# Attention scores as plain fp32 matmuls on four row groups, with q and k kept unsplit

**Profiler page.** One profiled execution on the slowest core, in us unless ns is written; L12 is line 12 of the kernel. 1 busy time (PEld: TensorE's weight loads), 2 busy tenths in 40 slices (PEclk: granted clock), 3 DMA queues, 4 the chain that ended last, 5 costly groups with the idle time before them and its releaser, 6 DMA issues.

```text
span 2213.8 us, 59241 instructions
## 1 busy us (share of the span) xinstructions
PE 2148.4 (97%) x19008; PEld 1896.4 (86%) x19008; DVE 1825.5 (82%) x7173; ACT 1815.9 (82%) x5774; POOL 1238.2 (56%) x909
## 2 busy tenths in 40 slices
PE   6799999999999999999999999999999999999997
PEld 5678888888888889888888888888888888888886
DVE  5788888888888888888888888888888888888863
ACT  4688888888888888889888889888889888888862
POOL 2565565565555565556566556566556566556531
PEclk8999999999999999999999999999999999999998
DMA  4111101101101101100101100101100101100000
GB/s 131 30 30 40 35 16 39 38 28 38 33 16 36 38 28 38 33 24 28 38 28 38 33 24 28 38 28 38 33 24 28 38 28 38 33 29 14 25 11 20
DMA packets 80766, 72.77 MB, mean 33 GB/s; under 512 B 3008, under 2 KB 72256, under 8 KB 80704
## 3 DMA queue, kind: packets, MB, share of 16 engines
q1 hardware_dynamic: 80704, 71.98, 10.6%
HBM read 55.20 MB, written 16.78 MB: 33 GB/s over the span
## 4 chain that ended last, share of the span: by engine, by line
PE 82%; DVE 7%; ACT 7%; issue 2%; POOL 1%; DMA 0%; DVEq 0%; SPq 0%; ACTq 0%; POOLq 0%
PE ps L402 59%; PE ps L384 9%; PE ps L371 8%; ACT pm L521 5%; PE ps L395 4%; DVE pm L698 1%; PE ps L413 1%; DVE r L798 1%; ACT acth L570 1%; ACT pt L529 1%; DVE stats L783 1%; DVE hf L751 1%; DVE x L770 0%; POOL pm L857 0%; PE ps L344 0%
## 5 line engine op out<-in xcount | busy, mean ns | idle before, releaser
L521 ACT ACTIVATE pm<-pm,nmax 128x128 f32<-128x128 f32 x2048 | 794.4, 394 | 71.9 <-DVE nmax L698 71.4
L857 POOL TENSOR_TENSOR pm<-pm,rinv 128x512 f32<-128x512 f32 x512 | 526.2, 1044 | 360.9 <-DVE rinv L713 360.9
L698 DVE CUSTOM_DVE_ANT_0 pm<-ps,m 128x128 f32<-128x128 f32 x2048 | 465.6, 283 | 22.0 <-PE ps L384 15.1
L521 ACT ACTIVATION_READ_ACCUMULATOR pm<-pm,nmax 128x1 f32 x2048 | 394.5, 193 | 0.0
L872 POOL TENSOR_TENSOR rstd<-veps,power 128x4 f32<-128x4 f32 x96 | 98.1, 1021 | 418.1 <-DVE veps L791 418.0
L384 PE MATMUL ps<-ident,pm 128*128 128x128 f32 x2048 | 299.4, 277 | 7.5 <-POOL pm L857 6.4
L402 PE MATMUL ps<-w2h,hh 128*128 128x256 f32 x1024 | 289.7, 283 | 3.2 <-DVE hl L805 3.2
L402 PE MATMUL ps<-w2h,hl 128*128 128x256 f32 x1024 | 286.9, 280 | 0.0
L402 PE MATMUL ps<-w2l,hh 128*128 128x256 f32 x1024 | 286.9, 280 | 0.0
L384 PEld LDWEIGHTS ps<-ident,pm 128*128 128x128 f32 x2048 | 236.3, 141 | 44.6 <-POOL pm L857 10.4
L805 DVE TENSOR_TENSOR hl<-ps,hh 128x512 fp32r<-128x512 f32 x256 | 173.4, 687 | 51.6 <-ACT ps L588 51.6
(11 more groups left out here) (148 smaller groups left out, 6238.9 us busy)
## 6 DMA issues: line engine op xcount, KB each, us to landing
xTr<-in_xT SPq DMA_DIRECT2D x32, 512.0 KB, 3.7
xy<-in_x SPq DMA_DIRECT2D x32, 512.0 KB, 3.9
out<-x SPq DMA_DIRECT2D x32, 512.0 KB, 2.9
m<-in_adj SPq DMA_DIRECT2D x32, 256.0 KB, 2.8
a<-in_adj SPq DMA_DIRECT2D x32, 256.0 KB, 4.2
r<-in_wo SPq DMA_DIRECT2D x2, 256.0 KB, 5.8
x<-in_w SPq DMA_DIRECT2D x1, 512.0 KB, 7.5
v<-in_w SPq DMA_DIRECT2D x1, 512.0 KB, 6.6
```

Of the source, the lines that this page charges most:

```text
L521: last = nc.scalar.activation(pm[:, g % 2, h, :], pm[:, g % 2, h, :], ACT.Exp, bias=nmax[:, g % 2, h:h + 1], scale=-1.0, accum_out=rsum[:, ...
L698: last = nc.vector.tensor_tensor_reduce(out=pm[:, g % 2, h, :], in0=src[:, j * N:(j + 1) * N], in1=m[:, g, :], scale=1.0, scalar=3e38, op0 ...
L857: tt(pm[:, g % 2, hs, :], pm[:, g % 2, hs, :], rinv[:, g % 2, hs].rearrange("p (h a) -> p h a", a=1).to_broadcast([P, HC, N]), ALU.mult).t ...
```

**Starting point.**

| | before |
|---|---|
| time, median of 3 runs | 2213.14 us (2211.17 to 2213.71) |
| the profiled execution: its time, its span | 2215.6 us, 2213.8 us |
| TensorE matmuls, busy | 2148.4 us (97%) |
| TensorE weight loads, busy | 1896.4 us (86%) |
| VectorE, busy | 1825.5 us (82%) |
| ScalarE, busy | 1815.9 us (82%) |
| GpSimd, busy | 1238.2 us (56%) |
| chain of work that ended last | PE 82%, DVE 7%, ACT 7% |
| mean granted TensorE clock | 0.986 of full speed |

**Computes.**

```python
# layer 0
q, k, v = (heads(x @ W + b) for W, b in ((Wq, bq), (Wk, bk), (Wv, bv)))   # 8 heads of 32
s = einsum("bhnd,bhmd->bhnm", q, k) / sqrt(32); s = where(adj == 0, -inf, s)
h = (softmax(s) @ v).reshape(b, n, d) @ Wo + bo
x = layernorm(h + x) * gamma + beta
# layer 1
nx = layernorm(x) * ln1_g + ln1_b
q, k, v = (heads(nx @ w + b) for w, b in ((wq, bq), (wk, bk), (wv, bv)))
s = q @ k.T / sqrt(32) + where(adj > 0, 0.1 * adj * adj, -inf)
x1 = x + (softmax(s) @ v).reshape(b, n, d) @ wo + bo
out = x1 + gelu((layernorm(x1) * ln2_g + ln2_b) @ w1 + b1) @ w2 + b2
```

**Change tried.** The scores are computed as plain fp32 matmuls: per head 32 rows, four heads abreast on the four row groups, each into a bank of its own; one call does two graphs of the block. q and k are kept once in fp32; ScalarE writes each with one biased copy, so the low parts, the padded k and their steps on VectorE and GpSimd go. A score bank now holds two heads of two graphs; masking follows that layout. Probabilities have four slots (one per graph) instead of two. The table of PSUM banks and the order of steps on each engine are new; below is the core, with TensorE's order.

```diff
-        q = [[sb(f"q{l}{p}", [P, C, T], F32R) for p in "hl"] for l in (0, 1)]
-        kp = [[sb(f"kp{l}{p}", [P, C, 2, T], F32R) for p in "hl"] for l in (0, 1)]
+        q = [sb(f"q{l}", [P, C, T]) for l in (0, 1)]
+        k = [sb(f"k{l}", [P, C, T]) for l in (0, 1)]
...
-        pm = sb("pm", [P, 2, H, N])
-        pt = sb("pt", [P, 2, H, N])
-        nmax = sb("nmax", [P, 2, H])
-        rsum = sb("rsum", [P, 2, H])
-        rinv = sb("rinv", [P, 2, H])
+        pm = sb("pm", [P, G, H, N])
+        pt = sb("pt", [P, G, H, N])
+        nmax = sb("nmax", [P, G, H])
+        rsum = sb("rsum", [P, G, H])
+        rinv = sb("rinv", [P, G, H])
...
-            def scores(l, b, g):
-                if exists(b):
-                    if isinstance(b, int) and l == 0 and b == 0 and g == 0:
+            def scores(l, b, half):
+                if exists(b):
+                    at_start = isinstance(b, int) and l == 0 and b == 0
+                    if at_start and half == 0:
                         shift_products()
-                    if g == 0:
-                        pe.wait_ge(kp_lo[l], C * (b + 1))
-                    outs = [open_job(b, f"S{l}", 2 * g + c) for c in (0, 1)]
-                    gs = slice(g * N, (g + 1) * N)
-                    for k in range(C):
-                        pair_of = slice(2 * k * N, 2 * (k + 1) * N)
-                        for t, (hq, hk) in enumerate(((0, 0), (1, 0), (0, 1))):
-                            for c in (0, 1):
-                                rows = slice(64 * c, 64 * c + 64)
-                                last = mm(outs[c][:, pair_of].rearrange("p (h n) -> p h n", h=2),
-                                          q[l][hq][rows, k, gs], kp[l][hk][rows, k, :, gs],
-                                          start=(t == 0), stop=(t == 2))
-                                if k == C - 1 and t == 2:
-                                    full(last, f"S{l}", 2 * g + c)
-                    if isinstance(b, int) and l == 0 and b == 0 and g == 0:
+                    if at_start and half == 1:
+                        pe.wait_ge(bias_step, 7)
+                    jobs = [(f"S{l}", HC * half + r) for r in range(HC)]
+                    outs = [open_job(b, *job) for job in jobs]
+                    if half == 0:
+                        taken_all(pe, b, jobs, [(f"QKV{l}", n) for n in (1, 3)])
+                    for a in (0, 1):
+                        gs = slice((2 * half + a) * N, (2 * half + a + 1) * N)
+                        for c in range(C):
+                            for r in range(HC):
+                                rows = slice(r * HD, (r + 1) * HD)
+                                at = (C * a + c) * N
+                                last = mm(outs[r][:, at:at + N], q[l][rows, c, gs], k[l][rows, c, gs],
+                                          start=True, stop=True)
+                                if a == 1 and c == C - 1:
+                                    full(last, *jobs[r])
+                    if at_start and half == 0:
                         second_products()
...
-            def qk_hi_out(l, b, n):
-                if exists(b):
-                    if l == 1 and n == 0 and isinstance(b, int) and b == 0:
+            def q_out(l, b, c):
+                if exists(b):
+                    if l == 1 and c == 0 and isinstance(b, int) and b == 0:
                         layer1_biases()
-                    src = filled(sc, b, f"QKV{l}", n)
-                    c = n % C
-                    if n < 2:
-                        nc.scalar.activation(q[l][0][:, c, :], src[:, :], ACT.Identity,
-                                             bias=nbq[:, l, c:c + 1]).then_inc(qk_hi[l], 1)
-                    else:
-                        for o in (0, 1):
-                            nc.scalar.activation(kp[l][0][:, c, o, :], src[:, :], ACT.Identity,
-                                                 bias=bkp[:, l, o, c:c + 1], scale=pair[:, o:o + 1])
-                        hf_free(f"k{l}", b, c)
-                        nc.scalar.activation(hf[:, c, :].bitcast(F32R), src[:, :], ACT.Identity,
-                                             bias=bk[:, l, c:c + 1]).then_inc(qk_hi[l], 1)
-                        if l == 0 and n == 3 and isinstance(b, int) and b == 0:
-                            split_wo()
-                            split_w2()
+                    src = filled(sc, b, f"QKV{l}", c)
+                    nc.scalar.activation(q[l][:, c, :], src[:, :], ACT.Identity,
+                                         bias=nbq[:, l, c:c + 1]).then_inc(free_of(f"QKV{l}", c), 1)
+                    if l == 0 and c == C - 1 and isinstance(b, int) and b == 0:
+                        split_wo()
+                        split_w2()
+
+            def k_out(l, b, c):
+                if exists(b):
+                    src = filled(sc, b, f"QKV{l}", C + c)
+                    nc.scalar.activation(k[l][:, c, :], src[:, :], ACT.Identity,
+                                         bias=cols[:, BK + l, c:c + 1]).then_inc(free_of(f"QKV{l}", C + c), 1)
...
-                    src = filled(dve, b, f"S{l}", 2 * g + c)
+                    jobs = [(f"S{l}", g // 2 * HC + r) for r in (2 * c, 2 * c + 1)]
+                    if g % 2 == 0:
+                        for job in jobs:
+                            filled(dve, b, *job)
                     dve.sem_inc(carried, 1)
-                    for j in range(HC):
-                        h = c * HC + j
-                        last = nc.vector.tensor_tensor_reduce(
-                            out=pm[:, g % 2, h, :], in0=src[:, j * N:(j + 1) * N],
-                            in1=m[:, g, :], scale=1.0, scalar=3e38, op0=ALU.add, op1=ALU.min,
-                            accum_out=nmax[:, g % 2, h:h + 1])
-                    last.then_inc(free_of(f"S{l}", 2 * g + c), 1)
+                    for r, job in zip((2 * c, 2 * c + 1), jobs):
+                        src = bank_of(*job)
+                        for j in range(C):
+                            h, at = place(HC * j + r), (g % 2 * C + j) * N
+                            last = nc.vector.tensor_tensor_reduce(
+                                out=pm[:, g, h, :], in0=src[:, at:at + N],
+                                in1=m[:, g, :], scale=1.0, scalar=3e38, op0=ALU.add, op1=ALU.min,
+                                accum_out=nmax[:, g, h:h + 1])
+                        if g % 2 == 1:
+                            last.then_inc(free_of(*job), 1)
+                    if g % 2 == 0:
+                        last.then_inc(masked[l], 1)
...
-            def qk_lo(l, b, n):
-                if exists(b):
-                    c = n % C
-                    src = bank_of(f"QKV{l}", n)
-                    dve.wait_ge(qk_hi[l], 4 * b + n + 1)
-                    if n < 2:
-                        nc.vector.scalar_tensor_tensor(q[l][1][:, c, :], src[:, :], nbq[:, l, c:c + 1],
-                                                       q[l][0][:, c, :].bitcast(F32), ALU.add, ALU.subtract)\
-                          .then_inc(free_of(f"QKV{l}", n), 1)
-                    else:
-                        nc.vector.scalar_tensor_tensor(hf[:, c, :], src[:, :], bk[:, l, c:c + 1],
-                                                       hf[:, c, :], ALU.add, ALU.subtract)\
-                          .then_inc(free_of(f"QKV{l}", n), 1)
...
-            def pad_k(l, b, n):
-                c = n % C
-                if exists(b):
-                    taken(pool, b, f"QKV{l}", n)
-                    tt(kp[l][1][:, c, :, :], hf[:, c:c + 1, :].to_broadcast([P, 2, T]),
-                       pair[:, :].rearrange("p (o a) -> p o a", a=1).to_broadcast([P, 2, T]),
-                       ALU.mult).then_inc(kp_lo[l], 1)
...
-                scores(X, i, 0); scores(X, i, 1); flip(Y, i - 2, 2, 0); flip(Y, i - 2, 2, 1); mlp_down(i - 3, 3)
-                flip(Y, i - 2, 3, 0); out_proj(Y, i - 2, 0); flip(Y, i - 2, 3, 1); qkv(X, i, 5)
-                flip_rows("T1", i - 1, 0); flip_rows("T1", i - 1, 1); values(Y, i - 2, 1); scores(X, i, 2)
-                flip(X, i, 0, 0); qkv(Y, i - 1, 0); flip(X, i, 0, 1); out_proj(Y, i - 2, 1); qkv(Y, i - 1, 1)
-                flip(X, i, 1, 0); flip(X, i, 1, 1); qkv(Y, i - 1, 2); qkv(Y, i - 1, 3); scores(X, i, 3)
-                values(X, i, 0); qkv(Y, i - 1, 4); flip(X, i, 2, 0); qkv(Y, i - 1, 5); flip_rows("T2", i - 2, 0)
-                flip_rows("T2", i - 2, 1); scores(Y, i - 1, 0); scores(Y, i - 1, 1); flip(X, i, 2, 1)
-                flip(X, i, 3, 0); mlp_up(i - 2, 0); flip(X, i, 3, 1); mlp_up(i - 2, 1); mlp_up(i - 2, 2)
-                values(X, i, 1); mlp_up(i - 2, 3); mlp_up(i - 2, 4); mlp_up(i - 2, 5); mlp_up(i - 2, 6)
-                out_proj(X, i, 0); mlp_up(i - 2, 7); out_proj(X, i, 1); flip(Y, i - 1, 0, 0); scores(Y, i - 1, 2)
-                scores(Y, i - 1, 3); qkv(X, i + 1, 0); flip(Y, i - 1, 0, 1); qkv(X, i + 1, 1); mlp_down(i - 2, 0)
```

(120 more changed lines are left out.)

32 lines of the change are left out of this document (3 added, 29 removed), and 22 rows, old and new, of the table JOBS.

**Predicted.** TensorE was taken to bound the kernel: scores falling from 6.7 to 4.0, perhaps 5, us an iteration save 1.7 to 2.6 us, times 32 about 55 to 84 us. It predicted 2145 us, range 2110 to 2195, faster 0.80.

**Outcome.** Faster: a run takes 4.1% less time than it did.

The changed kernel takes 2122.32 us (median of 4 runs, 2120.86 to 2123.65) against 2212.49 us before, a ratio of 0.9592 with a 95% interval of 0.9576 to 0.9609: 90 us less. The span of the profiled execution falls from 2213.8 to 2120.9 us.

What follows compares the result with a forecast made beforehand.

Steps and rivals of the forecast that it cites:

- TensorE bounds the kernel: Steady iteration: TensorE busy 64.35 of 64.60 us, VectorE 55.03, ScalarE 54.96; only TensorE's own time counts.
- Scores cost 6.7 us an iteration before and 4.0 to 5 after: Score matmuls: 48 pairs at 0.118 us plus five visits at 0.20 before; four visits of 16 fp32 matmuls after.
- the value product's 1.01 us: Nearest row for a new score visit: 16 fp32 matmuls, four abreast on column groups, 1.01 us with entry.
- 1.7 to 2.6 us less per iteration: Saving on the scores in each iteration; times 32, about 55 to 84 us.
- the likeliest value: Whole kernel after the change: 2145 us as the predicted time.
- The stretch of 64.60 us: What the forecast took as one steady iteration of the kernel before, with TensorE busy for 64.35 us.
- The rival: Score weight loads of four row groups serialize: 12.7 us an iteration plus 0.8, near 2430 us; slower given 0.15.

Runs made afterwards that it cites:

- the first placement: Changed kernel with idle copies and products put back on ScalarE, VectorE and GpSimd, ScalarE's copies ahead of the biased copy of k: 2377.71 us, 1.0745 of before.
- the run with it behind: Changed kernel with the same number of idle steps, each behind the step whose result TensorE needs, reading a constant tile: 2390.38 us, 1.0789 of before.

**Why the prediction was right, and where its sum was off.**

The main cause: TensorE was busy for practically all of an iteration, and the scores take less of it in the new form. As plain fp32 matmuls of 32 rows, four abreast on row groups (strips of 32 rows of TensorE), two graphs' scores take 1.10 us; in the old form of 64-row fp32r pairs, put into the same order and banks, they take 1.62 us. Putting that form alone back brought the time from 2122.3 to 2184.5 us, 62 of the 90 us.

- *TensorE bounds the kernel, so what the change takes from the other engines is off the path.* Right for an iteration of the kernel before: with the steps for low parts and padding shrunk and the rest left as it was, the iteration stayed at 66.1 us, and the 12 us that the time fell (2201.1 us) lie in the start and the end. It does not mean that the relief was idle: with about the same number of steps put back into the changed kernel it took 2377.7 us in one placement and 2390.4 in another. The new order of steps fits its own loads, and the added steps then stand on the chain that ended last, with 10 and 11% of the span. Whether another order of the changed kernel could carry them was not tried, and stays open.
- *Scores cost 6.7 us an iteration before and 4.0 to 5 after.* Measured: 7.17 and 4.41. The sum counted pairs (two old matmuls side by side), 0.118 us each, and visits (score matmuls that stand together), 0.20 us of entry each. These two prices were right: with the old form put back into the changed kernel a visit of 12 pairs takes 1.62 us. The mis-sized term is the five visits of the kernel before, which cost 0.30 us each beyond their pairs. Part of that is waits for a bank that ScalarE empties (7.1 us in 30 waits over the run); TensorE's weight loads also stood idle for the padded k (14.5 us in 34 waits in layer 1). The new visit of 1.10 us came close to the value product's 1.01 us, which was taken as its model.
- *1.7 to 2.6 us less per iteration, 55 to 84 us in all.* Measured 3.09 us and 90 us: 2.75 from the scores, just above the range, and 0.34 from other work, mostly the transposes of rows (2.02 to 1.75 us), which the sum left out. The time, 2122 us, lies within the forecast range of 2110 to 2195, 23 us below the likeliest value; it does so because the range reached past the sum, down to a gain of 102 us. The stretch of 64.60 us that the forecast called an iteration was not a whole one (66.155 us); the sum does not use it.
- *Start and end were not in the sum.* The start lost 6.9 us up to the first second-norm mark, because the first adjacency block was queued behind the weights: loading it first brought the time to 2113.0 us. The end gained 9.8 us. That the two nearly cancel is luck: neither was reckoned with.
- *The rival: weight loads of the four row groups one after another, 99 ns each, near 2430 us.* It did not happen, and its price was too high. With the four row groups taken one after another, a record (the trace has two to a plain fp32 matmul) takes 0.079 us and the kernel 2329 us. That run also shows how much hangs on the order of the loops: taking the row groups in turn is worth 207 us here, and without it the change would have lost 117 us. Neighbours shared a bank as well as a row group in that run, so it does not tell which of the two must alternate.
- *The rest of the gain, 28 us.* The relief alone, in the kernel before, brought 12.4 us. The relief together with the new order, banks and slots, but with score matmuls of the old form, took 2184.5 us, 16.5 us less again: an iteration of 65.15 us against 66.11, of which about 0.3 us are four score visits in place of five. So the order is a part of the gain that the sum did not have, though a smaller one than the form.

**What to carry to other kernels.**

When TensorE is busy for the whole iteration, price a change of its work by the spacing of starts, with what the first matmul of a new kind costs, taken from the nearest shape in the same trace; that gave 0.118 us a pair and 0.20 us an entry, as measured, and the value product stood in well for a packing that no row yet showed. When small-row matmuls are packed, issue neighbours to different row groups and different banks: the same instructions with one row group and its bank four matmuls long cost 2.74 instead of 1.10 us for two graphs. After any new order of steps, look at the start on its own: one transfer moved behind the weights held the first matmul from 11.3 to 27.7 us.

**What the runs showed that was not expected.**

- Steps added to engines that seemed to have room (49.6 and 51.6 us busy of 63.07 on VectorE and ScalarE) cost 255 and 268 us in the two placements tried. Over the run the first placement added 161 us of work on ScalarE, 164 on VectorE and 243 on GpSimd; nearly all that was lost shows as the steps of ScalarE and VectorE on the chain that ended last. Idle time on an engine was no room: where each list is fixed, steps of two engines can add up on the path.
- With the idle time came a lower clock: over the iteration with the work put back ahead of the hand-over, in which TensorE stood idle for 6.4 us, the mean granted clock was 0.98 of 2.4 GHz, and over the whole of the run with it behind 0.944; in the changed kernel's iteration, without idle time, it was 1.00, and over its whole run 0.989. From 1030.2 to 1033.6 us of that iteration, after TensorE had stood idle for 1.6 and 0.3 us, the clock was 1.2 GHz, and matmuls of 128x512 started 0.42 us apart instead of 0.23. That is part of why TensorE's busy time rose by 2.2 us for the same matmuls.
- On a single row group, the records of plain fp32 matmuls (two to a matmul) with 128 columns of weights each follow at 0.079 us, load included. The Trainium skill, "TensorE: Matmul & The Clock Gate", section "LDWEIGHTS (loading the stationary operand)", gives P / 1.2 ns for a load of P columns whatever its rows, which makes 107 ns for 128. The measured spacing is below that: either the figure is too high here or loads overlap on one row group, and no run tells which.
